# Level 1 mixing: Toeplitz columns as the moving side of the convolution, on eight array tiles, with the result turned back

## The chip, the cores and the metric

The kernel runs on one core of a Trainium2 chip as one program of 21,671 profiled instructions. The metric is the device time of one execution in microseconds. Before the change three runs took 1116.35, 1116.97 and 1122.05 us; the median is 1116.97.

## The reference

The program computes eight residual blocks over x of shape 32 x 64 x 128 (2048 tokens, 128 channels), an attention and a feed-forward block at each of four levels. The change lies in the attention block of level 1. There, after a sparse attention has given each token a context vector, two FiLM projections modulate the normalised input, and a state-space layer (S4D) mixes along the 64 positions of a sequence, each channel with a causal kernel K of its own:

```
def s4d(x, log_dt, A_re, A_im, C_re, C_im, D_skip):
    ...
    K = 2.0 * jnp.einsum('dn,dnl->dl', dC, powers).real
    n = 2 * L
    Kf = jnp.fft.rfft(K, n=n, axis=-1)
    xf = jnp.fft.rfft(x, n=n, axis=1)
    y = jnp.fft.irfft(xf * Kf.T[None], n=n, axis=1)[:, :L]
    return y + x * D_skip
```

For channel d this is y[n] = sum over m <= n of K[d, n - m] x[m], a 64 x 64 lower triangular Toeplitz matrix of its own for each of the 128 channels, applied to 32 sequences. The result is scaled by scale_out (one FiLM half, per token and channel), the other half and the normalised input z are added, and the sum is what the layer norm of the following feed-forward part reads.

## The kernel before

The 2048 tokens lie as 16 tiles of 128 tokens: partition p of tile t holds token 128 t + p, so the upper and the lower 64 partitions of a tile are two different sequences. NC = 4 groups of TC = 4 tiles are worked on together. The program is a row of stages; each opens its own scratch tiles and semaphores, writes one instruction list per engine by hand, and ends with a barrier over all engines (`Scratch.__exit__`). Inside a stage, order is what is written, and engines meet at counted semaphores.

The stage of this case is `stage_l1_mix` (line 1525). Ahead of it, `stage_l1_attention` has written two things that it reads: `film.mod` [128, 16, 128], the modulated input (token in tile, tile, channel), and `toeplitz.matrix` [128, 64, 128], built by 64 DMAs of line 1519: row m (once for each half of the partitions), output position n, channel d. In both the channel is the innermost index, so one channel's values lie 512 bytes apart.

The engines' lists in the stage:

- TensorE first computes FiLM's output projection (`film_out`, line 1548): four groups of four matmuls, each 128 tokens by 256 columns (scale and shift), into two alternating halves of the PSUM tile `p_film`. A group waits until VectorE has emptied its half two groups earlier. It then waits for the Toeplitz DMAs and does the convolution (`convolved`, line 1556) in four blocks of 32 channels. For each channel and each half there is one matmul: the Toeplitz matrix of that channel (64 x 64) is the stationary side, the channel's 16 tile columns of `film.mod` are the moving side. The result `p_y` [128, 128, 16] has tokens on partitions, as the later steps want them. The upper half uses one 64 x 64 tile of the array, the lower half the one diagonally across.
- ScalarE writes z, the normalised input, tile by tile (line 1570, 16 activations), and signals after each group of four.
- GpSimd adds one broadcast row to each group of z (line 1579).
- VectorE finishes scale_out (line 1588) and z (line 1591) group by group. Then, for each block of 32 channels, it multiplies `p_y` by scale_out (line 1596), and adds z into `text.data` (line 1599). The statistics of the result (lines 1602 and 1606) close the stage.

Of the kernel before, what the change touches and what calls it, by code (L numbers as in the profile page):

```python
# [704 lines left out]
class S4dKernel:  # L705
# [7 lines left out]
    ROWS = 8  # L713
# [811 lines left out]
def stage_l1_mix(core, film, toeplitz, text):  # L1525


    nc = core.nc
    BLOCK = D // NC
    with Scratch(core, "l1m") as s:  # L1530
        scale_out, z = s.sb("scale_out", [P, NT, D]), text.data
        scaled = s.sb("scaled", [P, 2, NT, BLOCK])
        stats = s.sb("stats", [P, NT, 6])
        minus = s.sb("minus", [P, NT])
        p_y = s.ps("p_y", [P, D, NT])
        p_film = s.ps("p_film", [P, 2, TC, 2 * D])
        minus_ready, film_done, out_ready, z_ready, z_offset, conv_done, scaled_ready, stored, stats_ready = s.sems_of(
            "minus_ready film_done out_ready z_ready z_offset conv_done scaled_ready stored stats_ready")

        with nc.Block() as block:  # L1540
            @block.tensor
            def _(pe):
                def film_out(c):
                    if c >= 2:
                        pe.wait_ge(out_ready, 2 * (c - 1))
                    for i in range(TC):
                        t = c * TC + i
                        last = pe.matmul(p_film[:, c % 2, i, :], film.film_ctxT[:, t * P:(t + 1) * P],
                                         film.weights_out[:].rearrange("p n d -> p (n d)"), start=True, stop=True)
                    last.then_inc(film_done, 1)  # L1550

                def convolved(b):
                    for d in range(b * BLOCK, (b + 1) * BLOCK):
                        for half in range(2):
                            rows = slice(half * S, (half + 1) * S)
                            last = pe.matmul(p_y[rows, d, :], toeplitz.matrix[rows, :, d], film.mod[rows, :, d], start=True, stop=True)
                    last.then_inc(conv_done, 1)

                for c in range(NC):
                    film_out(c)  # L1560
                for loaded in toeplitz.loaded:
                    pe.wait_ge(loaded, 16 * S // toeplitz.GROUPS)
                for b in range(NC):
                    convolved(b)

            @block.scalar
            def _(act):
                act.wait_ge(minus_ready, 1)
                for t in range(NT):
                    last = act.activation(z[:, t, :], core.x[:, t, :], ACT.Identity, bias=minus[:, t:t + 1], scale=core.rstd[:, t:t + 1])  # L1570
                    if t % TC == TC - 1:
                        last.then_inc(z_ready, 1)

            @block.gpsimd
            def _(pool):
# [6 lines left out]
            @block.vector  # L1582
            def _(dve):
                dve.scalar_tensor_tensor(minus[:], core.mv[:, :, 0], -1.0, core.rstd[:], ALU.mult, ALU.mult).then_inc(minus_ready, 1)
                for c in range(NC):
                    at = slice(c * TC, (c + 1) * TC)
                    dve.wait_ge(film_done, c + 1)
                    dve.tensor_tensor(scale_out[:, at, :], p_film[:, c % 2, :, 0:D], wide(film.spread[:, 0, :].unsqueeze(1), [P, TC, D]),
                                      ALU.add).then_inc(out_ready, 1)
                    dve.wait_ge(z_offset, c + 1)  # L1590
                    dve.tensor_tensor(z[:, at, :], z[:, at, :], p_film[:, c % 2, :, D:2 * D], ALU.add).then_inc(out_ready, 1)
                for b in range(NC):
                    ds = slice(b * BLOCK, (b + 1) * BLOCK)
                    dve.wait_ge(conv_done, b + 1)
                    dve.wait_ge(out_ready, 2 * NC)
                    dve.tensor_tensor(scaled[:, b % 2, :, :], p_y[:, ds, :].rearrange("p d t -> p t d"), scale_out[:, :, ds], ALU.mult)\
                        .then_inc(scaled_ready, 1)
                    dve.wait_ge(scaled_ready, b + 1)
                    dve.tensor_tensor(text.data[:, :, ds], scaled[:, b % 2, :, :], z[:, :, ds], ALU.add).then_inc(stored, 1)
                dve.wait_ge(stored, NC)  # L1600
                for t in range(NT):
                    last = dve.bn_stats(stats[:, t, :], text.data[:, t, :])
                last.then_inc(stats_ready, 1)
                dve.wait_ge(stats_ready, 1)
                for t in range(NT):
                    last = dve.bn_aggr(text.mv[:, t, :], stats[:, t, :])
                last.then_inc(stats_ready, 1)
                dve.wait_ge(stats_ready, 2)
# [1570 lines left out]
BLOCK = 16  # L3179
# [580 lines left out]
```

## Time and profile before

| what | value |
|---|---|
| median of three runs | 1116.97 us |
| the profiled execution: its own time and span | span 1116.9 us (it is one of the runs of 1116.35 to 1122.05 us) |
| TensorE matmul busy | 752.8 us, 67% |
| TensorE weight load busy | 553.6 us, 50% |
| VectorE busy | 760.6 us, 68% |
| ScalarE busy | 404.8 us, 36% |
| GpSimd busy | 380.6 us, 34% |
| convolution of the mixing stage (line 1556) | 28.4 us of TensorE, 512 passes |
| FiLM projection of the same stage (line 1548) | 9.1 us of TensorE, 32 passes |

No engine is busy all the time, so the shares of the whole span say little: each stage has a limit of its own. PE is TensorE's matmuls, PEld its weight loads, DVE VectorE, ACT ScalarE, POOL GpSimd. Every float32 matmul shows as two MATMUL records and two LDWEIGHTS records, so 256 matmuls are x512. Matmuls are pipelined; a record's length includes the way through the array, and the distance between starts tells the pace. `l_text` in the rows is `text.data`, which also holds z; `l_mod` is `film.mod`. A row of a timeline merges equal neighbours: its length runs from the first start to the last end.

### The profile page before, as it was taken

To read this page: it belongs to the slowest core of one execution; us is meant where nothing else is said; L and a number is where in the kernel's file an instruction comes from. 1 tells how busy PE (TensorE), PEld (TensorE's weight loads), DVE (VectorE), ACT (ScalarE), POOL (GpSimd) and SP (SyncE) were. 2 spreads that over 40 slices of the span, in tenths; PEclk is the share of its full clock that TensorE was granted. 3 is DMA by queue.
4 is the path that set the end of the run, shared out by engine and by line. 5 is a ranking of instruction groups with operands and counts; after the bars stand their busy time and mean duration, and the time that the engine had idled before them with its cause. 6 is when DMAs were issued, how large, how long until landed. Compare 5 with 4: busy or idle time off the path is not lost. (4 is left out here: it accounts for less than half of the span.)

```text
span 1116.9 us, 21671 instructions
## 1 busy us (share of the span) xinstructions
PE 752.8 (67%) x7873; PEld 553.6 (50%) x7883; DVE 760.6 (68%) x2393; ACT 404.8 (36%) x775; POOL 380.6 (34%) x478
## 2 busy tenths in 40 slices
PE   4787488466666958353799655439799999951232
PEld 2565244245454936331798434225678787730111
DVE  4789568699994247555588357674356787859985
ACT  3688543243333044231223242415254444420121
POOL 3554699333334041057244100010022222214454
PEclk9899699555555669555899959759799999975555
DMA  8500000011100050011644200000000000000000
GB/s 306 186 2 2 1 1 1 5 56 54 42 1 1 2 88 6 1 57 48 196 162 155 90 1 1 1 0 1 1 2 3 3 2 3 2 1 1 9 10 19
DMA packets 23419, 42.56 MB, mean 38 GB/s; under 512 B 2658, under 2 KB 13507, under 8 KB 22580
## 3 DMA queue, kind: packets, MB, share of 16 engines
q1 hardware_dynamic: 21044, 36.50, 9.9%
q0 software_dynamic: 2272, 4.69, 1.3%
q8 instruction: 64, 1.05, 0.4%
q14 instruction: 39, 0.32, 0.1%
HBM read 22.56 MB, written 8.40 MB: 28 GB/s over the span
## 5 line engine op out<-in xcount | busy, mean ns | idle before, releaser
L3061 POOL TENSOR_TENSOR l3x_probs<-l3x_E,l3x_inv 128x1024 f32<-128x1024 f32 x16 | 30.9, 1933 | 98.9 <-DVE l3x_inv L3103 98.9
L2054 POOL DMA_INDIRECT moe_replies<-l1gb_inbox x39 | 37.7, 967 | 56.8 <-DVE l1gb_inbox L2203 52.2
L362 ACT ACT_TABLE_LOAD x8 | 10.3, 1283 | 114.8 <-PEq L151 114.8
L2154 ACT ACTIVATE l1gb_hidden<-l1gb_hidden 128x512 f32<-128x512 f32 x39 | 24.6, 630 | 74.9 <-DVE l1gb_hidden L2189 70.6
L2100 PE MATMUL l1gb_p_h<-l1gb_xT,l1gb_w_now 128*128 128x128 f32 x312 | 44.6, 288 | 6.1 <-issue 5.0
L680 POOL TENSOR_TENSOR l0x_kspread<-l0x_kT,l0x_groupmask 128x512 f32<-128x512 f32 x32 | 32.7, 1042 | 44.7 <-ACT l0x_kT L604 44.6
L963 PE MATMUL l0f_p_h<-l0f_hpad,l0f_taps 128*128 128x512 f32 x96 | 43.2, 596 | 3.3 <-DVE l0f_hpad L1025 3.2
L3089 DVE TENSOR_REDUCE l3x_top<-l3x_p_s 128x8 f32<-128x512 f32 x32 | 20.6, 686 | 35.9 <-PE l3x_p_s L2932 35.9
L2100 PEld LDWEIGHTS l1gb_p_h<-l1gb_xT,l1gb_w_now 128*128 128x128 f32 x312 | 39.5, 198 | 10.2 <-issue 9.3
L3522 PE MATMUL l3fb_p_h<-identity_bf,l3fb_hq 128*128 128x128 bf16 x64 | 8.3, 310 | 52.7 <-DVE l3fb_hq L3401 49.6
L3387 POOL TENSOR_TENSOR l3fb_h_a<-l3fb_h_a,l3fb_h_big 128x512 f32<-128x512 f32 x16 | 22.6, 1434 | 58.3 <-DVE l3fb_h_big L3381 58.3
L2109 PE MATMUL l1gb_p_y<-params_l1w,l1gb_hidden 128*128 x312 | 41.1, 275 | 0.8 <-ACT l1gb_hidden L2154 0.8
L3067 POOL TENSOR_TENSOR l3x_xb<-x,out_bias_l_bo 128x128 f32<-128x128 f32 x16 | 7.3, 456 | 99.9 <-DVE x L3120 99.9
L2189 DVE TENSOR_TENSOR l1gb_hidden<-l1gb_p_h,params_l1g 128x512 f32<-128x512 f32 x39 | 26.8, 688 | 19.0 <-issue 11.8
L2109 PEld LDWEIGHTS l1gb_p_y<-params_l1w,l1gb_hidden 128*128 128x128 f32 x312 | 37.9, 192 | 0.9 <-issue 0.9
L2050 POOL DMA_INDIRECT moe_slots<-l1g_rows,l1g_slot_of x32 | 34.9, 1091 | 10.0 <-issue 10.0
L1310 DVE MATCH_REPLACE8 l1a_left<-l1a_best,l1a_left 128x64 f32<-128x64 f32 x192 | 38.0, 209 | 0.0
L2912 PE MATMUL l3x_p_qk<-ctxT,params_l3x 96*128 96x128 f32 x256 | 33.9, 289 | 3.8 <-PEq L151 3.8
L3522 PEld LDWEIGHTS l3fb_p_h<-identity_bf,l3fb_hq 128*128 128x128 bf16 x64 | 6.2, 140 | 58.6 <-DVE l3fb_hq L3401 58.6
L2921 PE MATMUL l3x_p_qk<-l3x_xnT,params_l3x 128*128 128x128 f32 x256 | 34.5, 291 | 0.6 <-ACT l3x_xnT L3005 0.6
L2912 PEld LDWEIGHTS l3x_p_qk<-ctxT,params_l3x 96*128 96x128 f32 x256 | 32.5, 206 | 3.9 <-issue 3.9
L2971 PE MATMUL l3x_p_t<-params_l3x,l3x_oT 128*64 128x128 f32 x256 | 33.0, 285 | 1.9 <-DVE l3x_oT L3115 1.9
(696 smaller groups left out, 2439.5 us busy)
## 6 DMA issues: line engine op xcount, KB each, us to landing
l1gb_w_now<-params_l1w SPq DMA_DIRECT2D x39, 256.0 KB, 2.6
params_l1w<-in_l1w SPq DMA_DIRECT2D x2, 2048.0 KB, 11.9
l_toeplitz<-s4d_lags SPq DMA_DIRECT2D x64, 64.0 KB
moe_slots<-l1f_blank SPq DMA_DIRECT2D x1, 2535.0 KB, 15.8
l1gb_inbox<-moe_slots SPq DMA_DIRECT2D x9, 260.0 KB, 4.7
params_l3x<-in_l3x SPq DMA_DIRECT2D x1, 2048.0 KB, 22.2
l1g_rows<-moe_replies SPq DMA_DIRECT2D x8, 256.0 KB, 5.6
params_l2x<-in_l2x SPq DMA_DIRECT2D x1, 1028.5 KB, 15.9
```

What stands on the lines that cost most here:

```text
L680: pool.tensor_tensor(kspread[:, b, :, :], wide(kT[:, b * S:(b + 1) * S].unsqueeze(1), [P, HG, S]), wide(groupmask[:].unsqueeze(2), [P, HG, ...
L963: last = pe.matmul(p_h[:, k, :].rearrange("p (b n) -> p b n", n=S), taps[:, 3 * k + side, :], hpad[:, k, :, side:side + S], start=(side == ...
L1310: last = dve.match_replace(left[:, h, :], best[:, r, h, :], src[:, h, :], TAKEN)
L2050: pool.indirect_dma_start(moe.slots[:, :], bass.IndirectOffsetOnAxis(slot_of[:, k, t:t + 1], 0), rows[:, t, k, :], None).then_inc(scattere ...
L2054: pool.indirect_dma_start(moe.replies[:, :], bass.IndirectOffsetOnAxis(inbox[:, j, D:D + 1].bitcast(I32), 0), outbox[:, j, :], None).then_ ...
L2100: last = pe.matmul(p_h[j % 2][:, k * P:(k + 1) * P], w1_now[j % AHEAD][:, k * P:(k + 1) * P], xT[j % 2][:], start=True, stop=True)
L2109: last = pe.matmul(p_y[j % 2][:, 0:D], g[j % 2][:, k * P:(k + 1) * P], w2[:, bass.ds(e * F + k * P, P)], start=(k == 0), stop=(k == K - 1))
L2189: dve.tensor_tensor(blocks(h[j % 2]), blocks(p_h[j % 2]), wide(w("b1")[:, bass.ds(e * K, K)].unsqueeze(2), [P, K, P]), ALU.add).then_inc(h ...
L2912: last = pe.matmul(p_qk[:, j, :], w("Wk", DC)[:, j * P:(j + 1) * P], core.ctxT[0:DC, t * P:(t + 1) * P], start=True, stop=True)
L2921: last = pe.matmul(p_qk[:, j, :], w("Wq")[:, j * P:(j + 1) * P], xnT[:], start=True, stop=True)
L2971: last = pe.matmul(p_t[b * S:(b + 1) * S, 0, :], oT[:, b, j, :], wo[b][:, j * D:(j + 1) * D], start=(j == 0), stop=(j == J - 1))
L3061: pool.tensor_tensor(Pn[:], E[:], wide(inv[:].rearrange("p a j -> p j a").unsqueeze(3), [P, J, 2, S]), ALU.mult)\
```

## The change

The convolution's two operands change places. The 16 tile columns of `film.mod` for one channel become the stationary side (64 x 16), the channel's Toeplitz matrix becomes the moving side (64 x 64). A result then has tiles on 16 partitions and positions along the columns. Eight array tiles of 64 rows by 32 columns are used in turn: two halves, and four groups (`QUADS`) of 32 channels that go to partitions 0, 32, 64 and 96. A block b is now 8 channels out of each of the four groups. Since its result lies turned, three steps are new: ScalarE copies a block out of PSUM into `lines` (`keep`, two copies of 128 x 512), TensorE transposes it in eight 128 x 128 pieces (`turn`), and VectorE multiplies the transposed result, reading it with a step of 128 columns. As 16 of each 32 partitions are never written, VectorE clears `p_conv` once at the start.

Room: the blocks alternate between two PSUM places, of which the second is `p_film`'s halves, so block 1 waits until all of FiLM's output has been used; the second `lines` place is the storage of `film_ctxT`, which FiLM's projection has read by then. Block 0 is put between FiLM's second and third group on TensorE, and its copies ahead of the last four z activations on ScalarE.

```diff
-    BLOCK = D // NC
+    QUADS, ROWS = 4, 32
+    PER = D // QUADS
+    BLOCK = PER // NC
...
-        scaled = s.sb("scaled", [P, 2, NT, BLOCK])
+        spent = film.film_ctxT[:, 0:BLOCK * P].rearrange("p (i h n) -> p i h n", i=BLOCK, h=2)
+        lines = [s.sb("lines", [P, BLOCK, 2, S])[:], spent]
...
-        p_y = s.ps("p_y", [P, D, NT])
...
+        p_conv, p_turned = s.ps("p_conv", [P, 2, BLOCK, S]), s.ps("p_turned", [P, BLOCK, P])
...
+        conv_room = [p_conv, p_film[:, 0, :, :].rearrange("p i n -> p (i n)").rearrange("p (h i n) -> p h i n", h=2, i=BLOCK)]
+        turn_room = [p_turned, p_film[:, 1, :, :].rearrange("p i n -> p (i n)").rearrange("p (i n) -> p i n", i=BLOCK)]
...
                 def convolved(b):
-                    for d in range(b * BLOCK, (b + 1) * BLOCK):
+                    if b == 0:
+                        pe.wait_ge(blanked, 1)
+                    elif b == 1:
+                        pe.wait_ge(out_ready, 2 * NC)
+                    else:
+                        pe.wait_ge(lines_ready, 2 * (b - 1))
+                    for i in range(BLOCK):
                         for half in range(2):
                             rows = slice(half * S, (half + 1) * S)
-                            last = pe.matmul(p_y[rows, d, :], toeplitz.matrix[rows, :, d], film.mod[rows, :, d], start=True, stop=True)
+                            for q in range(QUADS):
+                                d = q * PER + b * BLOCK + i
+                                last = pe.matmul(conv_room[b % 2][q * ROWS:q * ROWS + NT, half, i, :], film.mod[rows, :, d],
+                                                 toeplitz.matrix[rows, :, d], start=True, stop=True)
                     last.then_inc(conv_done, 1)
+                def turn(b):
+                    pe.wait_ge(lines_ready, 2 * b + 2)
+                    if b >= 2:
+                        pe.wait_ge(scaled_ready, b - 1)
+                    for i in range(BLOCK):
+                        last = pe.transpose(turn_room[b % 2][:, i, :], lines[b % 2][:, i, :, :].rearrange("p h n -> p (h n)"), core.ident[:])
+                    last.then_inc(turned, 1)
...
+                def keep(b):
+                    act.wait_ge(conv_done, b + 1)
+                    if b >= 2:
+                        act.wait_ge(turned, b - 1)
+                    for half in range(2):
+                        act.copy(lines[b % 2][:, :, half, :], conv_room[b % 2][:, half, :, :]).then_inc(lines_ready, 1)
...
+                dve.memset(p_conv[:], 0.0).then_inc(blanked, 1)
...
                 for b in range(NC):
...
+                    dve.wait_ge(turned, b + 1)
+                    by_token = turn_room[b % 2].rearrange("p i (g t) -> p t g i", g=QUADS)[:, 0:NT, :, :]
+                    dve.tensor_tensor(channels(scale_out[:], b), by_token, channels(scale_out[:], b), ALU.mult).then_inc(scaled_ready, 1)
                     dve.wait_ge(scaled_ready, b + 1)
-                    dve.tensor_tensor(text.data[:, :, ds], scaled[:, b % 2, :, :], z[:, :, ds], ALU.add).then_inc(stored, 1)
+                    dve.tensor_tensor(channels(text.data[:], b), channels(scale_out[:], b), channels(z[:], b), ALU.add).then_inc(stored, 1)
```

TensorE's list before, from the last instructions of the stage ahead (`l1a`) to the first of the next one (`l1f`); `l1m` names this stage's tiles, `l1m_p_y` the convolution's result.

```order
L1485 MATMUL l1a_p_film<-l_film_weights,l_film_ctxT 128x256
L1199 UNCONDITIONAL_BRANCH
L1541 UNCONDITIONAL_BRANCH
L1548 MATMUL l1m_p_film<-l_film_weights_out,l_film_ctxT 128x256 x16
L1556 MATMUL l1m_p_y<-l_mod,l_toeplitz 64x16 x256
L1540 UNCONDITIONAL_BRANCH
L1650 UNCONDITIONAL_BRANCH
L1809 MATMUL l1f_p_count<-moe_lower,ones 128x40
```

The convolution is one run of 256 behind all of FiLM's matmuls.

And TensorE's list now, from FiLM's first two groups (x8) to block 2's convolution; `l1m_p_film` with 16x64 or `identity` beside it is the second PSUM place, and `l_film_ctxT` there is the second `lines` place.

```order
L1558 MATMUL l1m_p_film<-l_film_weights_out,l_film_ctxT 128x256 x8
L1574 MATMUL l1m_p_conv<-l_toeplitz,l_mod 16x64 x64
L1558 MATMUL l1m_p_film<-l_film_weights_out,l_film_ctxT 128x256 x8
L1583 MATMUL l1m_p_turned<-identity,l1m_lines 128x128 x8
L1574 MATMUL l1m_p_film<-l_toeplitz,l_mod 16x64 x64
L1583 MATMUL l1m_p_film<-identity,l_film_ctxT 128x128 x8
L1574 MATMUL l1m_p_conv<-l_toeplitz,l_mod 16x64 x64
```

The one run of 256 has become four of 64 with eight transposes behind each; the first stands ahead of FiLM's last two groups, the others have a block's transposes ahead of them in the queue.

ScalarE's list in the stage now; before, it was the 16 activations of z (line 1570 there, 1602 here) and nothing else.

```order
L1602 ACTIVATE l_text<-x,l1m_minus,x_rstd 128x128 x12
L1610 COPY l1m_lines<-l1m_p_conv 128x8x64 x2
L1602 ACTIVATE l_text<-x,l1m_minus,x_rstd 128x128 x4
L1610 COPY l_film_ctxT<-l1m_p_film 128x8x64 x2
L1610 COPY l1m_lines<-l1m_p_conv 128x8x64 x2
L1610 COPY l_film_ctxT<-l1m_p_film 128x8x64 x2
```

Block 0's two copies stand ahead of the last four activations, so these wait for block 0's convolution.

## Rows read from the trace of the kernel before

**Rows 1.** Tile l1m_p_y: count, duration ns min/median/max, first and last start.

```profile
...
L1556 PE MATMUL l1m_p_y<-l_mod,l_toeplitz x512: 257/267/279, 363.6 to 391.7; 64*64 64x16 f32 x171
L1596 DVE TENSOR_TENSOR l1m_scaled<-l1m_p_y,l1m_scale_out x4: 690/690/692, 370.9 to 392.0; 128x512 f32<-128x512 f32 x4
...
  DVE l1m_scaled L1596: 22.8, 4
...
```

**Rows 2.** Timeline 352 to 366 us: start us, length us, engine, line, operation, count.

```profile
...
354.60 0.17 DVE L1584 SCALAR_TENSOR_TENSOR l1m_minus<-x_mean_var,x_rstd 128x16 f32<-128x16 f32 x1 [4.66 <-PEq L151]
354.60 9.11 PE L1548 MATMUL l1m_p_film<-l_film_weights_out,l_film_ctxT 128*128 128x256 f32 x32 [3.32 <-PEq L151]
354.81 6.26 ACT L1570 ACTIVATE l_text<-x,l1m_minus,x_rstd 128x128 f32<-128x128 f32 x16 [3.07 <-DVE l1m_minus L1584]
...
358.39 0.69 DVE L1588 TENSOR_TENSOR l1m_scale_out<-l1m_p_film,l_film_spread 128x512 f32<-128x512 f32 x1 [3.62 <-PE l1m_p_film L1548]
...
359.61 1.27 POOL L1579 TENSOR_TENSOR l_text<-l_text,l_film_spread 128x512 f32<-128x512 f32 x1 [0.27 <-ACT l_text L1570]
360.29 0.69 DVE L1588 TENSOR_TENSOR l1m_scale_out<-l1m_p_film,l_film_spread 128x512 f32<-128x512 f32 x1 [0.62 <-PE l1m_p_film L1548]
...
363.64 2.60 PE L1556 MATMUL l1m_p_y<-l_mod,l_toeplitz 64*64 64x16 f32 x44
...
364.36 0.68 DVE L1591 TENSOR_TENSOR l_text<-l_text,l1m_p_film 128x512 f32<-128x512 f32 x1
```

**Rows 3.** Windows: length; PE, PEld, DVE, ACT, POOL busy (records); clock; DMA share; GB/s.

```profile
...
371.00:378.00 7.00, 7.00 (x132) 7.00 (x130) 1.34 (x3) 0.00 (x0) 0.00 (x0) 0.50 0.01 2
...
```

**Rows 4.** Timeline 384 to 410 us, the end of the stage and the next.

```profile
...
392.05 0.69 DVE L1596 TENSOR_TENSOR l1m_scaled<-l1m_p_y,l1m_scale_out 128x512 f32<-128x512 f32 x1 [5.63 <-PE l1m_p_y L1556]
392.77 0.69 DVE L1599 TENSOR_TENSOR l_text<-l1m_scaled,l_text 128x512 f32<-128x512 f32 x1
393.50 3.19 DVE L1602 BATCH_NORM_STATS2 l1m_stats<-l_text 128x6 f32<-128x128 f32 x16
...
398.84 1.28 ACT L362 ACT_TABLE_LOAD   x1 [37.77 <-PEq L151]
...
400.97 1.65 ACT L315 ACTIVATE l1f_l_text_xn<-l_text,f_l_text_minus_mean_rstd,l_text_rstd 128x128 f32<-128x128 f32 x4 [0.53 <-DVE f_l_text_minus_mean_rstd L305]
...
```

**Rows 5.** Windows of line 1556 alone: PE busy, PEld busy, clock, DMA share, GB/s.

```profile
...
364.00:368.00 4.00, 4.00 (x78) 4.00 (x76) 1.00 0.01 4
372.00:376.00 4.00, 4.00 (x78) 4.00 (x76) 0.50 0.01 4
...
```

**Rows 6.** Timelines of TensorE with small tiles, at 814, 306 and 62 us.

```profile
814.14 1.16 PE L2932 MATMUL l3x_p_s<-l3x_kT,l3x_qT 64*64 64x64 f32 x64 [0.26 <-ACT l3x_qT L3019]
...
306.25 0.53 PE L1222 MATMUL l1a_p_scores<-l1a_kT,l1a_qT 32*64 32x64 f32 x16 [1.06 <-DVE l1a_score L1296]
...
61.99 0.63 PE L500 MATMUL l0x_p_o<-l0x_PT,l0x_vblock 128*32 128x64 f32 x32
```

**Rows 7.** Windows, columns of Rows 3: the clock in rows 6 and 9.

```profile
...
461.40:463.40 2.00, 1.95 (x9) 1.56 (x9) 2.00 (x9) 0.76 (x2) 0.00 (x0) 0.50 0.00 0
31.90:33.10 1.20, 1.20 (x12) 1.12 (x11) 1.17 (x2) 0.60 (x3) 0.73 (x1) 1.00 0.98 410
814.10:815.30 1.20, 1.16 (x65) 1.09 (x65) 0.53 (x2) 0.90 (x1) 0.48 (x1) 1.00 0.00 0
306.20:306.80 0.60, 0.55 (x17) 0.43 (x17) 0.57 (x4) 0.07 (x1) 0.36 (x1) 0.50 0.00 0
...
```

**Rows 8.** Timeline of ScalarE, 26 to 27.5 us: a pair of copies.

```profile
...
26.08 1.07 ACT L632 COPY l0x_PT<-l0x_p_probsT 128x512 f32<-128x512 f32 x2 [1.08 <-PE l0x_p_probsT L481]
...
```

**Rows 9.** Timelines of TensorE at 461 and 32 us: eight transposes each.

```profile
461.45 2.05 PE L1880 MATMUL l1ga_p_x<-identity,l1g_rows 128*128 128x128 f32 x8 [17.81 <-DVE l1g_rows L1950]
...
31.95 1.04 PE L481 MATMUL l0x_p_probsT<-identity,l0x_E 128*128 128x128 f32 x8
```

**Rows 10.** Lines of VectorE, 0 to 40 us: busy us, mean ns, idle before.

```profile
...
L229 DVE MEMSET ctxT<- 1x2048 f32 x1 | 1.8, 1765 | 1.3 <-PEq L3752 1.3
...
```

More of the change, by code:

```diff
@@ L1557, in convolved @@
                     last.then_inc(conv_done, 1)
-                for c in range(NC):
-                    film_out(c)
+                def turn(b):
[5 more added lines that the diff above has]
+                    last.then_inc(turned, 1)
@@ L1561, in _ @@
+                film_out(0)
+                film_out(1)
                 for loaded in toeplitz.loaded:
                     pe.wait_ge(loaded, 16 * S // toeplitz.GROUPS)
-                for b in range(NC):
+                convolved(0)
+                film_out(2)
+                film_out(3)
+                turn(0)
+                for b in range(1, NC):
                     convolved(b)
+                    turn(b)
             @block.scalar
             def _(act):
-                act.wait_ge(minus_ready, 1)
@@ L1569, in _, with offset @@
[L1569 to L1572, printed above, removed]
+                def offset(c):
+                    for t in range(c * TC, (c + 1) * TC):
+                        last = act.activation(z[:, t, :], core.x[:, t, :], ACT.Identity, bias=minus[:, t:t + 1], scale=core.rstd[:, t:t + 1])
+                    last.then_inc(z_ready, 1)
@@ new lines, in keep @@
+                def keep(b):
[4 more added lines that the diff above has]
+                        act.copy(lines[b % 2][:, :, half, :], conv_room[b % 2][:, half, :, :]).then_inc(lines_ready, 1)
+                act.wait_ge(minus_ready, 1)
+                for c in range(NC - 1):
+                    offset(c)
+                keep(0)
+                offset(NC - 1)
@@ L1574, in _ @@
+                for b in range(1, NC):
+                    keep(b)
             @block.gpsimd
@@ L1591, in _ @@
                     dve.tensor_tensor(z[:, at, :], z[:, at, :], p_film[:, c % 2, :, D:2 * D], ALU.add).then_inc(out_ready, 1)
+                dve.wait_ge(out_ready, 2 * NC)
                 for b in range(NC):
[L1593 to L1597, printed above, removed]
+                    dve.wait_ge(turned, b + 1)
+                    by_token = turn_room[b % 2].rearrange("p i (g t) -> p t g i", g=QUADS)[:, 0:NT, :, :]
+                    dve.tensor_tensor(channels(scale_out[:], b), by_token, channels(scale_out[:], b), ALU.mult).then_inc(scaled_ready, 1)
                     dve.wait_ge(scaled_ready, b + 1)
-                    dve.tensor_tensor(text.data[:, :, ds], scaled[:, b % 2, :, :], z[:, :, ds], ALU.add).then_inc(stored, 1)
+                    dve.tensor_tensor(channels(text.data[:], b), channels(scale_out[:], b), channels(z[:], b), ALU.add).then_inc(stored, 1)
                 dve.wait_ge(stored, NC)
```

6 lines of the change are left out of this document (4 added, 2 removed).

## The prediction

> **What bounds the kernel now.** I read the tile view of the convolution's result first, then the timeline around it, then busy time by stretch, and last small matmuls elsewhere in the trace that resemble the new ones. The tile view [rows 1] shows 512 recorded passes for the 256 matmuls of line 1556 (two each), from 363.6 to 391.7 us, and VectorE waiting for them four times, 22.8 us in all. The timeline [rows 2] shows that FiLM's 16 matmuls, ScalarE's 16 activations, GpSimd's and VectorE's first additions are over by 365.04 (364.36 + 0.68). From then on TensorE is alone: between 371 and 378 us it is busy 7.00 of 7.00, VectorE 1.34, ScalarE and GpSimd 0.00 [rows 3]. The last block's two VectorE instructions end at 393.46 (392.77 + 0.69), statistics follow, and the next stage's first work is at 398.84 [rows 4]. A barrier stands on both sides of the stage, so what the stage loses or gains moves everything behind it.
>
> What sets the pace of these passes? 28.1 us over 511 steps is 55 ns a pass. The two halves use two different array tiles, so a round of two passes takes 110 ns. The pace is the same at either clock: 78 passes are seen in 4 us at a granted clock of 1.00 and 78 at 0.50 [rows 5]. So the array's clock does not set it. A pass loads 64 stationary columns that lie 512 bytes apart (one channel of the Toeplitz tile) and streams 16 columns. The score matmuls of line 2932 load and stream 64 columns that lie side by side: 64 passes on four tiles, 16 rounds, in 1.16 us [rows 6], at most 73 ns a round with both ends counted, at full clock [rows 7]. I read the 110 ns as the price of stepping through 64 stationary columns, 1.7 ns each, with the 16 streamed ones beside it.
>
> The Trainium skill ("Advanced Engine Details and Errata", section "SBUF Cachelines") says that accesses which land in a new 16-byte line each time pay a penalty. Rows 5 agree in direction. By that rule the streamed Toeplitz column pays too, and a round of 110 ns holds; without it a round would be 73 ns at most, and the sum below 2.4 us lower.
>
> **The change part by part.** Removed: the 28.4 us of TensorE in rows 1. Added: the same 256 matmuls with roles swapped (16 stationary columns, 64 streamed, both 512 bytes apart) on eight tiles, 32 transposes, eight ScalarE copies, one VectorE clear. Call R the time of a round in which each of eight tiles does one pass; there are 512/8 = 64 rounds, 16 in each of four blocks.
>
> R is not in this trace. Below: side by side columns, 73 ns. Above: if the four column tiles of a half, which read the same 64 partitions, took turns, each at today's 110 ns, R is 440 ns; the same end results if the 110 ns belongs to the 16 streamed columns (6.9 ns each, 64 of them). I take 110 ns, since the nearest row is the same 64 elements at the same step, only as the other operand. Two rows say that the tiles run together: eight tiles of 32 rows do 16 passes in 0.53 us at half clock, and four column tiles over the same 128 partitions do 32 passes in 0.63 us [rows 6, 7]. In both the columns lie side by side.
>
> Block 0 now stands between FiLM's second and third group. The second group's result reached VectorE at 360.29 [rows 2], so block 0 starts about 360.3. 16 rounds of 0.11 are 1.76, and the last pass needs about 0.3 (median 267 ns in rows 1): 362.35. ScalarE copies it out in two instructions; such a pair took 1.07 [rows 8], with 0.1 for the signal: 363.5. Here the added wait bites: ScalarE's last four activations of z are queued behind these copies. Four took 1.65 [rows 4], then GpSimd's 1.27, then VectorE's 0.68 [rows 2]: all of z and scale_out are ready at 367.1 instead of 365.04. Block 1 waits for exactly that, since it writes over FiLM's room. FiLM's groups 2 and 3 (3.4 us today, from about 360.2 to 363.64) and block 0's transposes lie under this chain.
>
> Blocks 1 to 3 do not overlap. TensorE's queue is convolution, transposes, convolution, and the transposes wait for ScalarE's copies, so the next block's convolution stands behind them although its own room is free. One block: 1.76 + 0.3, signal 0.1, copies 1.07, signal 0.1, then eight transposes. Eight took 2.05 at half clock and 1.04 at full clock [rows 7, 9]; their last run-out overlaps, so the next block starts some 1.75 or 0.85 after the first. I take half clock, which today's stage has from 371 on [rows 3]: 5.08 us a block. Block 3 starts at 367.1 + 2 x 5.08 = 377.3, its transposes end at 377.3 + 1.76 + 0.3 + 0.1 + 1.07 + 0.1 + 2.05 = 382.7, and two VectorE instructions of 0.69 [rows 1, 4] end the stage's chain at 384.1. Before it was 393.46: 9.4 us less. At full clock throughout the end is 381.3, 12.2 us less.
>
> The Trainium skill ("TensorEngine Tiling (Array Packing)", section "PSUM Bottleneck") warns that tiling speeds TensorE up and leaves the copy out of PSUM as the limit, and advises ScalarE and VectorE together. Here 1.07 us of copies stand against 1.76 of convolution, one after the other. Were a block's copies split over both engines, the sum would be some 2 us lower (0.5 for each of four blocks).
>
> Costed at nothing: the clear of 1024 columns, about 0.9 us by the 1.77 for 2048 columns [rows 10], between 354.8 and VectorE's first FiLM addition at 358.39 [rows 2]; without that cover block 0 would start up to 0.9 later, but it starts at 360.3. The VectorE products read PSUM with a step of 512 bytes, today's with 64 bytes take 690 ns, and today's FiLM additions, which do not step, 678 [rows 1, 2]: the step is almost free; the next step up could cost up to another 0.7, of which only the last block's shows. The copies write in runs of 64, between 1.07 and perhaps 1.4 a pair: 1.3 us over four blocks at most. Changes of tile shape, eight of them, stand beside the 0.3 us of today's one between 363.3 and 363.64 [rows 2]; most of that is the wait for the last FiLM pass, and I allow 0 to 1 us in all.
>
> The profiled execution's span is 1116.9, the median of the runs 1116.97, so span and time are the same to 0.1 and nothing lies around it: 1116.9 - 9.4 = 1107.5.
>
> **The rivals.**
> First, the streams share: the column tiles of a half read the same 64 partitions, and stepping reads go two at a time. R is 0.22, 64 x 0.11 = 7.0 us come back, 1114.5. For it: nothing here has more than two stepped streams on one partition (one stationary, one moving). Against: those two show no slowing, and four side by side streams run together [rows 6].
> Second, slower: they go one at a time. R is 0.44, 21.1 us come back, 1107.5 + 21.1 = 1128.6. Eight tiles would then do nothing that two did not, and copies and transposes come on top. It decides from R = 0.11 + 9.4/64 = 0.257 upward. For it: the upper reading of the 110 ns above. Against: 6.9 ns for a column has no like in the trace.
> Third, better than forecast: the clock stays at 1.00 through the stage, as it does at 364 to 368 [rows 5], and R falls towards 0.073: 12.2 + 2.4 us, 1102.3.
> That the gain is given back later I hold unlikely, since a barrier follows; the granted clock of later stages may fall otherwise by a microsecond or so.
>
> **How the numbers follow.** Forecast with its third variant 0.62, of which 0.05 lie below 1103.5; its own range is 1103.5 to 1111.4. Streams shared to a degree, R from 0.17 to 0.34: 0.21. One at a time or nearly: 0.17. 0.5% is 5.6 us, about what a measurement of this kernel can tell from no change: 1111.4 to 1122.6. Faster needs a gain over 5.6, R below 0.17: 0.62. Within: 0.21, R between 0.17 and 0.34. Slower: 0.17. The range goes from 1103.5 up to 1123, which leaves out 0.05 below and some 0.16 above.
>
> **What would show it.** In the changed profile: the conv passes of a block 16 rounds long, 1.8 us from first to last start (1.0 to 1.2: third rival; 3.5: first; 7: second). Eight starts close together and then a gap. z complete near 367.1, and the last VectorE addition ending near 384. TensorE idle about 1.2 us in each block, ended by ScalarE's copy. The prediction is wrong if a round is above 0.17 us, if the transposes take over 2.1 us a block, or if the stage ends as said and the total does not follow.

## The result

The changed kernel took 1103.75 us, the median of 4 runs (1103.25 to 1104.0), against 1118.56 us, the median of 4 runs (1116.35 to 1122.05), for the kernel before. The ratio is 0.9858, 95% interval 0.9828 to 0.9887. The forecast was 1107.5 us. A later and longer comparison gave a smaller gain (0.9904, 0.9879 to 0.9929, below): the first four runs lie at the low edge of what the changed kernel does.

The profiled execution of the changed kernel has a span of 1101.9 us and took 1103.66, so 1.76 us lie outside the span.

The view of the line with the new convolution (columns: instructions, then the shortest, median and longest in ns, then first and last start) answers to the tile view of before [rows 1]:

```profile
L1574 PE MATMUL l1m_p_conv<-l_toeplitz,l_mod x256: 297/331/335, 358.7 to 373.2; 64*16 64x64 f32 x128
L1574 PE MATMUL l1m_p_film<-l_toeplitz,l_mod x256: 296/332/335, 366.2 to 378.0; 64*16 64x64 f32 x128
...
who waited for it (us, times):
  ACT l_film_ctxT L1610: 8.7, 2
  ACT l1m_lines L1610: 6.8, 2
```

The reader is to see two tiles of 256 recorded passes (blocks 0 and 2, blocks 1 and 3), over at 378.3 instead of 392.0, and that it is now ScalarE's copies, and no longer VectorE, that wait for the passes. The timeline of block 0 and of the chain behind it (start, duration, engine, line, count):

```profile
358.68 2.53 PE L1574 MATMUL l1m_p_conv<-l_toeplitz,l_mod 64*16 64x64 f32 x128
...
361.31 1.07 ACT L1610 COPY l1m_lines<-l1m_p_conv 128x512 f32<-128x512 f32 x2 [3.04 <-PE l1m_p_conv L1574]
362.26 1.65 ACT L1602 ACTIVATE l_text<-x,l1m_minus,x_rstd 128x128 f32<-128x128 f32 x4
...
363.99 1.27 POOL L1625 TENSOR_TENSOR l_text<-l_text,l_film_spread 128x512 f32<-128x512 f32 x1 [4.27 <-ACT l_text L1602]
...
365.50 0.68 DVE L1638 TENSOR_TENSOR l_text<-l_text,l1m_p_film 128x512 f32<-128x512 f32 x1
```

It is the chain that the prediction drew: copies before ScalarE's last four activations, then GpSimd, then VectorE, at 366.18 the release of block 1. The last block and the end of the stage, in the same view, which answers to [rows 4]:

```profile
374.78 1.09 PE L1583 MATMUL l1m_p_turned<-identity,l1m_lines 128*128 128x128 f32 x8 [1.23 <-ACT l1m_lines L1610]
...
375.80 2.53 PE L1574 MATMUL l1m_p_film<-l_toeplitz,l_mod 64*16 64x64 f32 x128
...
378.44 1.07 ACT L1610 COPY l_film_ctxT<-l1m_p_film 128x512 f32<-128x512 f32 x2 [3.71 <-PE l1m_p_film L1574]
...
379.57 1.09 PE L1583 MATMUL l1m_p_film<-identity,l_film_ctxT 128*128 128x128 f32 x8 [1.23 <-ACT l_film_ctxT L1610]
380.70 0.69 DVE L1643 TENSOR_TENSOR l1m_scale_out<-l1m_p_film,l1m_scale_out 128x512 f32<-128x512 f32 x1 [3.28 <-PE l1m_p_film L1583]
381.42 0.69 DVE L1645 TENSOR_TENSOR l_text<-l1m_scale_out,l_text 128x512 f32<-128x512 f32 x1
```

The last addition ends at 382.11; before, at 393.46 [rows 4]. Convolutions start at 366.23, 371.01 and 375.80: 4.78 us a block. Busy time by stretch (length of the stretch; busy time and count of TensorE's passes, its weight loads, VectorE, ScalarE, GpSimd; then the granted clock), which answers to [rows 3]:

```profile
367.00:371.00 4.00, 2.78 (x108) 2.28 (x88) 0.74 (x1) 1.07 (x2) 0.00 (x0) 1.00 0.01 4
371.00:375.00 4.00, 2.77 (x131) 2.40 (x131) 1.47 (x2) 1.07 (x2) 0.00 (x0) 1.00 0.02 4
375.00:379.00 4.00, 3.33 (x136) 2.81 (x134) 1.47 (x2) 0.56 (x2) 0.00 (x0) 1.00 0.02 4
```

In before, TensorE was busy without a pause and was granted 1.00 (2.4 GHz) at 364 to 368 and 0.50 (1.2 GHz) at 372 to 376 [rows 5]. Now it is busy 2.8 of 4 us, pauses for the copies, and keeps 1.00 until the transposes are over. Experiments seven and ten say more on whether the pauses are the reason.

**Where the 15 us come from.** The spans are 1116.86 and 1101.94, 14.9 apart. The stage, from its first FiLM pass to the next stage's first work, takes 34.2 us instead of 44.3: 10.1. Another 1.3 us are gone before the stage begins (353.31 instead of 354.57), where both kernels do the same, and 0.6 between the stage and the cross-attention of level 3. The last 3.0 lie in that cross-attention, 600 us later, in code that the change does not touch. Its output projection in before and, below it, in the changed kernel:

```profile
979.78 3.68 PE L2941 MATMUL l3x_p_o<-params_l3x,ctxT 96*64 96x512 f32 x8 [1.33 <-DVE l3x_oT L3115]
```

```profile
968.21 1.94 PE L2987 MATMUL l3x_p_o<-params_l3x,ctxT 96*64 96x512 f32 x8 [1.34 <-DVE l3x_oT L3161]
```

Eight equal passes take twice as long in before, whose granted clock there (980 to 987) is 0.53. Whether that belongs to the change is asked below.

### The profile page after: what moved, and what is told of

Read it like the earlier page. It is cut to its first block and busy times, and to the rows that moved or that the text cites. A ratio compares the mean times of both kernels' runs of the same rounds, so it can differ in the third digit from the quotient of the medians.

```text
span 1101.9 us, 21745 instructions
## 1 busy us (share of the span) xinstructions
PE 732.1 (66%) x7905; PEld 535.0 (49%) x7915; DVE 761.7 (69%) x2394; ACT 408.9 (37%) x783; POOL 380.7 (35%) x478
```

## The experiments

Two questions. What sets the 145 ns of a round (eight passes, 2.20 us from the first start to the last of a block's 128), where 110 were forecast? And how much of the 15 us is the change's? "Round" is read from the starts of the passes; "conv to statistics" is the time from the first pass of the convolution to the first statistics instruction, 29.86 us in before and 23.47 in the changed kernel. In the experiments where columns are taken side by side, or left out, the sums are other sums; the amount of work per pass is told in each.

**One: the streamed columns side by side.**

```diff
-  toeplitz.matrix[rows, :, d], start=True, stop=True)
+  toeplitz.matrix[rows, d // 2, (d % 2) * S:(d % 2 + 1) * S], start=True, stop=True)
```

> The streamed 64 columns are taken side by side from the Toeplitz tile instead of 512 bytes apart (so the convolution multiplies by other numbers than the reference does); stationary columns stay stepped. The changed kernel's round of eight passes is 145 ns (2.32 us from first to last start of a block's 16 rounds). Theory C, the eight tiles draw on a common supply of stepped reads per half (4 tiles x 80 elements in 145 ns): what is left is 4 x 16 stepped elements, so the round falls to 56 to 65 ns and a block's passes to 1.2 us with their ends. Theory S, in one tile the load of 16 stepped columns and the stream of 64 follow each other: 27 + 55 + 8, a round of about 90 ns, 1.7 us a block. Theory I, the round is set by the issue of sixteen instructions: 145 ns as before, 2.5 us a block.

```profile
358.47 1.51 PE L1574 MATMUL l1m_p_conv<-l_toeplitz,l_mod 64*16 64x64 f32 x128
```

A block's passes start within 1.30 us instead of 2.20, a round of 55 to 150 ns, 81 on average (the last block needs 1.52, since one of its rounds takes 0.29 us); conv to statistics 19.42; 1103.2 us in its one run. The step of 512 bytes in the streamed columns is what costs. That instruction issue alone sets 145 ns falls: the same 128 passes go out in 1.30 us. Theory C has the direction, but its 56 to 65 ns were too low; seven looks for the floor.

**Two: the stationary columns side by side.**

```diff
-  film.mod[rows, :, d],
+  film.mod[rows, d // 8, (d % 8) * NT:(d % 8 + 1) * NT],
```

> The 16 stationary columns are taken side by side instead of 512 bytes apart (other numbers than the reference's); the streamed 64 stay stepped. Theory C: 4 x 64 stepped elements and little else, 116 to 125 ns a round, 2.2 us a block with its ends. Theory S: 110 + 13 + 8, about 130 ns. Theory I: 145 ns. If the streams alone set the pace at the 1.7 ns an element that the kernel before shows for its loads, 110 ns.

```profile
357.45 2.54 PE L1574 MATMUL l1m_p_conv<-l_toeplitz,l_mod 64*16 64x64 f32 x128
```

Nothing moves: 2.21 us, 146 ns a round, conv to statistics 23.52, 1105.83 us. Stepping through 16 stationary columns is hidden beside the streams. Theory C's 116 to 125 ns did not come out: the stationary elements do not draw on what the streams share. Theory I names the 145 ns that were measured, but one has ruled it out.

**Three: both side by side.** The two edits above together.

> Both operands side by side (other numbers than the reference's). Theory C and theory S: 56 to 75 ns a round, as four tiles show in the level 3 scores. Theory I: 145 ns, 2.5 us a block. It gives the floor of a round on eight tiles.

```profile
358.93 1.43 PE L1574 MATMUL l1m_p_conv<-l_toeplitz,l_mod 64*16 64x64 f32 x128
```

1.21 us, 76 ns a round, conv to statistics 18.86, 1101.82 us. Little more than the streamed side alone gives.

**Four: two column tiles of each half instead of four.** The passes of four channels go to two tiles of 32 columns, two after each other on each (half of the results are written over).

```diff
-  conv_room[b % 2][q * ROWS:q * ROWS + NT, half, i, :], film.mod[rows, :, d],
+  conv_room[b % 2][(q % 2) * ROWS:(q % 2) * ROWS + NT, half, i, :], film.mod[rows, :, d],
```

> The same 256 stepped matmuls go to two column tiles for each half instead of four, so two of the four channel groups overwrite the other two's place and their results are left out; a round is then four passes, and a block has 32 rounds. Theory C, a common supply: four passes need half the elements of eight, so the round falls until one tile's own stream sets it, 110 ns; a block's passes take about 3.5 us. Theory S, each tile by itself: a round stays 145 ns, a block's passes take 4.65 us. If the four tiles had taken turns all along, a block would stay at 2.5 us.

```profile
359.71 3.71 PE L1574 MATMUL l1m_p_conv<-l_toeplitz,l_mod 64*16 64x64 f32 x128
```

Four passes take exactly 110 ns now, so eight take 220, and a block 3.43 us from first to last start; conv to statistics 28.73, 1118.5 us. So a tile's stepped stream costs 1.72 ns an element (110 / 64) where two run on the same 64 partitions. Had these two only shared the pace that four get (256 elements in 145 ns), they would need 73 ns; so the 110 is the limit of each tile, and the two do not hinder each other. Four do: they need 145 ns where 110 would be free of any hindrance. Both halves worked in every run, so whether the four tiles of a half or all eight share the limit is not shown. The prediction's price for one stream was right, and its assumption that four on a half run as freely as one was not.

**Five and six: the old form, with one side at a time side by side.** Was the 110 ns of the old round the stationary side's, as the prediction read it?

```diff
   five:
-  toeplitz.matrix[rows, :, d],
+  toeplitz.matrix[rows, d // 2, (d % 2) * S:(d % 2 + 1) * S],
   six:
-  film.mod[rows, :, d], start=True, stop=True)
+  film.mod[rows, d // 8, (d % 8) * NT:(d % 8 + 1) * NT], start=True, stop=True)
```

> The old form again, with the 64 stationary Toeplitz columns of a pass taken side by side (they are then other numbers of the same tile, so the sums are other sums); the 16 streamed columns stay 512 bytes apart. In the old form a round of two passes took 110 ns. If that was the price of stepping through 64 stationary columns (the prediction's reading), a round falls to some 40 to 73 ns (four passes that load and stream 64 columns side by side took at most 73), the 256 rounds of the stage to 10 to 19 us instead of 28, and the whole run becomes some 9 to 18 us shorter, as short as the changed kernel. If the 110 ns belonged to the 16 stepped streamed columns, the round stays at 110 ns and the time where it was.

> The old form again, with the 16 streamed columns of a pass taken side by side (other numbers of the same tile), the 64 stationary Toeplitz columns still 512 bytes apart. If the 110 ns of a round is the stationary side's (the prediction's reading), nothing moves: 110 ns a round, 28 us of passes, the time of the kernel before. If it is the streamed side's, the round falls to 73 ns or less and the time by 9 us or more.

Five by stretch (columns as above):

```profile
360.00:364.00 4.00, 4.00 (x144) 4.00 (x142) 1.44 (x3) 0.00 (x0) 0.00 (x0) 1.00 0.02 4
...
372.00:376.00 4.00, 4.00 (x80) 4.00 (x78) 0.00 (x0) 0.00 (x0) 0.00 (x0) 0.50 0.00 0
```

At a granted clock of 1.00 a round of two passes falls from 110 to 58 ns (by starts; the counts of the view take in passes that reach over an edge). At 0.50 it is 107. Six stays at 110 ns throughout, as its row shows when read beside rows 1:

```profile
L1556 PE MATMUL l1m_p_y<-l_mod,l_toeplitz x512: 257/267/280, 362.5 to 390.6; 64*64 64x16 f32 x171
```

Five: conv to statistics 24.89, 5.0 us less than before, 1111.11 us; six: 29.87 and 1120.88, beside one run of the kernel before of 1114.27. So the stepped stationary side it was, and six bears that out in full. But five gained 5.0 us in the stage where 9 to 18 were expected, and this shows a gap in the prediction's argument. It read "the same pace at either clock" as proof that the clock does not set the pace. At 0.50 the clock alone would have given 107 ns; the step gives 110; the two limits happen to lie side by side, and an equal pace could not tell them apart.

**Seven: 16 of the 64 streamed columns**, still stepped; three quarters of the sums are left out.

```diff
-  conv_room[b % 2][q * ROWS:q * ROWS + NT, half, i, :], film.mod[rows, :, d],
-  toeplitz.matrix[rows, :, d], start=True, stop=True)
+  conv_room[b % 2][q * ROWS:q * ROWS + NT, half, i, 0:NT], film.mod[rows, :, d],
+  toeplitz.matrix[rows, 0:NT, d], start=True, stop=True)
```

> The changed kernel with only the first 16 of a channel's 64 Toeplitz columns streamed, still 512 bytes apart (three quarters of the sums are left out); stationary side, tiles, order and copies as they are. If the four column tiles of a half share one supply of stepped elements (256 elements in 145 ns), a round now streams 64 elements a half, 36 ns by that price, and something else sets the pace: between 36 and the 76 to 81 ns that a round took with the columns side by side; a block's passes start within 0.6 to 1.3 us instead of 2.2. If a round's price were a fixed one for each of eight passes and not for the elements, it stays at 145 ns. If stepping is costed by element but each tile for itself (1.72 ns each), 16 elements take 28 ns and the outcome reads as in the first case: this run alone doesn't part those two.

```profile
358.84 1.29 PE L1574 MATMUL l1m_p_conv<-l_toeplitz,l_mod 64*16 64x16 f32 x128
```

1.10 us from first to last start (1.37 in the last block, where one round takes 0.36 us), 65 to 69 ns in most rounds; conv to statistics 19.46, 1103.99 us. A quarter of the stream gives half of the round: the price goes with the elements down to a floor of some 67 ns for eight passes. The floor is the same in block 2, which had a granted clock of 0.50 from 367.4 to 370.8. What sets it was not tried.

**Eight and nine: both kernels once more, with more rounds.**

> The kernel before, profiled once more and timed against itself: a control. The changed kernel is 15.0 us shorter by its span, but its mixing stage only 10.1 us; 3.0 us lie in the level 3 attention (201.3 against 198.2 us), whose last 7 us ran at half clock in the profile of before. Theory P, the granted clock there falls now one way, now the other, whatever the kernel: this second profile shows 198 us in some runs and the spread of before's own runs (1116 to 1122 us) is made of such stretches. Theory Q, the level 3 stage is slow in the kernel before always and fast in the changed one: 201.3 us again. The ratio should be 1.000 either way, with single runs between 1115 and 1122.

> The changed kernel once more, timed in five rounds. Theory P: its runs too should sometimes carry the 3 us, so some lie at 1106 to 1107, and the ratio to before moves towards the stage's own 10.1 us, 0.990. Theory Q: all runs at 1103 to 1104 and a ratio of 0.986. In its profile the mixing stage is 28.8 us from FiLM's first pass to the last product, at full clock.

The kernel before against itself: 1119.94 us median of 12 runs (1114.34 to 1122.8), ratio 1.0009 (0.999 to 1.0029). The changed kernel: 1107.32 us median of 6 runs (1103.92 to 1111.48), ratio 0.9904 (0.9879 to 0.9929) against 17 runs of before with a median of 1118.25. Over these 29 runs of before the mean is 1118.95, over the changed kernel's six and its first four 1105.98: 13.0 us apart, with a standard error of 1.0 from their spreads of 2.5 and 2.9. The first four runs of the changed kernel spread over 0.75 us; six later ones over 7.6. The stage's 10.1 us lie 2.8 standard errors below that, 13.1 with the cross-attention's 3.0 lie on it, and all 15 of the first pair of profiles lie two above. Neither theory came out whole: before showed 201.2 us again (Q), but the changed kernel's runs reach 1111.5 (P), although its second profile shows 198.2.

Is the cross-attention's part the change's? The profiles of both kernels and of all experiments, side by side (us; the numbers are those of the experiments, ten to twelve below; the cross-attention is measured from the end of the statistics ahead of it to the next stage's first work):

| kernel | conv to statistics | level 3's cross-attention | span |
|---|---|---|---|
| before | 29.86 | 201.27 | 1116.9 |
| before again (eight) | 29.86 | 201.16 | 1118.4 |
| six | 29.87 | 201.23 | 1119.1 |
| five | 24.89 | 201.18 | 1109.3 |
| four | 28.73 | 201.67 | 1116.8 |
| changed | 23.47 | 198.24 | 1101.9 |
| changed again (nine) | 23.48 | 198.22 | 1102.2 |
| two | 23.52 | 198.29 | 1104.1 |
| one | 19.42 | 198.23 | 1101.5 |
| seven | 19.46 | 198.25 | 1102.3 |
| three | 18.86 | 198.24 | 1100.1 |
| ten | 20.79 | 198.23 | 1106.1 |
| eleven | 19.17 | 198.20 | 1104.3 |
| twelve | 19.21 | 201.66 | 1102.7 |

The convolution's stretch repeats to 0.01 us. The cross-attention has two lengths, 3 us apart. All four profiles of the old form have the long one, eight of the ten of the new form the short one, but four and twelve, also of the new form, the long one. So it is not fixed by the form; a part of it may go with the change, and how it would is open.

**Ten: the blocks overlap.** TensorE convolves block b before it turns block b-1, so that ScalarE's copies lie beside the next convolution.

```diff
-  for b in range(1, NC):
+  convolved(1)
+  for b in range(2, NC):
       convolved(b)
-      turn(b)
+      turn(b - 1)
+  turn(NC - 1)
```

> TensorE's list changed: the next block's convolution stands ahead of a block's transposes, so it runs while ScalarE copies. If the 1.2 us that TensorE idles in each of blocks 1 to 3, and its wait behind them, are the only cost, then of 4.8 us a block some 3.3 us stay (2.4 convolution and 0.9 transposes) for two of three blocks, the last still shows its copies: the stage ends 3 to 4 us earlier, 1100 us. If the stage is bound otherwise (VectorE's 1.4 us a block, ScalarE's 1.1), also. If streaming during the copies slowed the copies, less than 2 us.

TensorE's timeline in blocks 1 and 2:

```profile
370.49 2.53 PE L1574 MATMUL l1m_p_film<-l_toeplitz,l_mod 64*16 64x64 f32 x128 [0.50 <-DVE l_text L1640]
372.79 0.99 PE L1574 MATMUL l1m_p_conv<-l_toeplitz,l_mod 64*16 64x64 f32 x35
374.01 1.94 PE L1574 MATMUL l1m_p_conv<-l_toeplitz,l_mod 64*16 64x64 f32 x93 [0.23 <-issue]
375.89 1.09 PE L1583 MATMUL l1m_p_film<-identity,l_film_ctxT 128*128 128x128 f32 x8
```

Block 2 follows block 1 at once; no idle time ended by ScalarE is left between them. Conv to statistics is 20.79, 2.7 less than the changed kernel, where 3 to 4 were expected; 1103.65 us median of 6 runs (1099.69 to 1107.82), ratio 0.9854 (0.983 to 0.9878). In the midst of block 2 TensorE stands for 0.23 us, and one round takes 0.68 us instead of 0.145, with no releaser in the timeline; in block 3 one takes 0.46.

TensorE has hardly a pause left, and yet it keeps its clock (columns as in the stretches above):

```profile
371.00:381.00 10.00, 9.59 (x384) 8.04 (x368) 2.40 (x5) 3.26 (x6) 0.00 (x0) 1.00 0.02 5
```

In seven, whose TensorE paused for the copies, the clock fell to 0.50 for 3.4 us. So the pauses alone do not explain why the changed stage was granted 1.00 to its end; what does is open.

**Eleven: overlap, and the Toeplitz tile laid channel by channel**, which takes the step out of the streamed columns. The result is the same.

```diff
-  self.matrix = sb("toeplitz", [P, S, D])
+  self.matrix = sb("toeplitz", [P, D, S])
...
-  src = self.lags[S - m:2 * S - m, :].rearrange("n d -> (n d)").partition_broadcast(2)
+  src = self.lags[:, S - m:2 * S - m].partition_broadcast(2)
...
-  toeplitz.matrix[rows, :, d], start=True, stop=True)
+  toeplitz.matrix[rows, d, :], start=True, stop=True)
```

> As the run with overlapping blocks, and the Toeplitz tile is laid out by channel, with the 64 positions side by side: the lags go to memory by channel and the 64 DMAs fetch runs of 256 bytes. The streamed columns then lie side by side as in the experiment that took a block's passes from 2.53 to 1.6 us with their ends: 0.9 us in block 0 and some 2 us in the others come on top of the overlap, the stage ends 6 to 8 us earlier than the changed kernel's, 1096 to 1098 us. Rival: the 64 DMAs with runs of 256 bytes take so long that the convolution waits for them; they have from 227 to 358 us, and in the changed kernel they need 77 us.

```profile
371.32 0.56 PE L1575 MATMUL l1m_p_conv<-l_toeplitz,l_mod 64*16 64x64 f32 x31
373.84 1.15 PE L1575 MATMUL l1m_p_conv<-l_toeplitz,l_mod 64*16 64x64 f32 x93 [1.95 <-issue]
374.92 1.09 PE L1584 MATMUL l1m_p_film<-identity,l_film_ctxT 128*128 128x128 f32 x8
375.94 0.44 PE L1575 MATMUL l1m_p_film<-l_toeplitz,l_mod 64*16 64x64 f32 x27
377.56 1.23 PE L1575 MATMUL l1m_p_film<-l_toeplitz,l_mod 64*16 64x64 f32 x101 [1.18 <-issue]
```

Conv to statistics 19.17; 1102.23 us median of 6 runs (1099.55 to 1106.01), ratio 0.9849 (0.9824 to 0.9873). The passes are fast, but TensorE stands for 1.95 and 1.18 us inside them and waits for nothing shown in the timeline. The stretch is 4.3 us shorter than the changed kernel's, where 6 to 8 were expected. The rival, late DMAs, is there in small: the convolution does not wait for them (their last packets start by 360 us, block 0 follows FiLM's second group at 363.47), but SyncE issues the last of them until 355.83, behind the last work of the stage ahead, and TensorE's wait at the barrier before the stage is 4.12 us instead of 3.32. That lies outside the stretch that is compared here; twelve has it too, 4.09.

**Twelve: the channel rows alone**, in the order of the changed kernel.

> The changed kernel with the Toeplitz tile laid channel by channel, so that a channel's 64 columns stand side by side, and the order of the changed kernel (no overlap of blocks). The same result. If the gaps of 1 to 2 us inside the passes of the version with both edits came from the overlap (short passes and transposes issued without a pause, TensorE short of instructions), they are gone here: 128 passes of a block start within 1.3 us as when only the streamed columns were taken side by side, the stage takes 27.7 us (that run's; the version with both took 28.65, the changed kernel 32.0), and the time is some 4 us below the changed kernel's: 1100 to 1103 by the runs so far. If the gaps came from the other layout or its DMAs, they are here too, and the stage takes 29 us or more.

```profile
365.05 1.52 PE L1575 MATMUL l1m_p_film<-l_toeplitz,l_mod 64*16 64x64 f32 x128 [0.51 <-DVE l_text L1639]
367.73 1.09 PE L1584 MATMUL l1m_p_film<-identity,l_film_ctxT 128*128 128x128 f32 x8 [1.16 <-ACT l_film_ctxT L1611]
368.75 1.51 PE L1575 MATMUL l1m_p_conv<-l_toeplitz,l_mod 64*16 64x64 f32 x128
371.44 1.09 PE L1584 MATMUL l1m_p_turned<-identity,l1m_lines 128*128 128x128 f32 x8 [1.17 <-ACT l1m_lines L1611]
```

The gaps are gone with the overlap, so they do not come from the new layout (small ones stand without overlap too, in the last blocks of one and seven): a block's 128 passes start within 1.30 us, a block takes 3.70. Conv to statistics is 19.21, as with both edits: in that version the gaps ate what the overlap gave. 1101.94 us median of 5 runs (1099.02 to 1104.47), ratio 0.9845 (0.9819 to 0.987), against 0.9904 (0.9879 to 0.9929) for the changed kernel in the longer of its two comparisons; the means are 1101.8 (5 runs) and 1106.0 (10). It has the lowest median of all, though ten and eleven lie within its interval. The stage up to the end of the first statistics was 29.1 us and not 27.7: FiLM before block 0 ran at a granted clock of 0.54 here, and at 0.71 in the run from which 27.7 was taken:

```profile
351.80:358.50 6.70, 6.67 (x16) 5.11 (x16) 2.37 (x4) 4.72 (x12) 3.79 (x3) 0.54 0.05 10
```

What holds TensorE up in ten and eleven is not settled, but the trace's DMA records bear on it. A queue named instruction moves 16 KB about once a block in every version, here in eleven (busy share of the 16 DMA engines in 40 slices from 371 to 375 us; then packets, MB and share):

```profile
DMA  0070000000000000000000000000000000000007
q8 instruction: 2, 0.03, 4.0%
```

These two transfers start at 371.26 and 374.91 and land at 372.54 and 376.17; TensorE goes on at 373.84 and 377.56, 1.30 and 1.39 us later. In ten the two long rounds end 1.38 and 1.44 us behind a landing, in seven's last block 1.60. In twelve the landings at 367.40 and 370.89 lie 1.35 and 1.57 us ahead of the next block's start, and no gap shows. That TensorE runs short of instructions there fits all of this; no run changed the supply, so it is not shown.

## Why the prediction was wrong, by its steps

The direction and the stage's gain came out: 9.4 us forecast, 10.1 measured. Two terms of that sum were mis-sized, the round and the clock; that they nearly cancel is luck. The step that failed for the time is the one that let nothing but "a microsecond or so" happen outside the stage: 4.9 us of the spans' 14.9 lie there. The prediction's own sign for it, that the stage ends as said and the total does not follow, came true. The measured 1103.75 is 0.25 us above the range's lower end, but as a ratio, 0.9858, it is below the 0.988 that 1103.5 makes of 1116.97. In the later comparison the ratio is 0.9904, inside the range and near the forecast's 0.9915, so how much of the 4.9 us comes back from run to run is open.

- **The round, R.** Forecast 110 ns, bounds 73 and 440; measured 145. A block's passes take 2.53 instead of 2.06, 1.9 us more over four blocks. The step that failed is the one that let four column tiles of a half run free because four tiles with columns side by side do: those rows [rows 6] show that the tiles run together, not that stepped reads do. The first rival (the streams share, two at a time, 220) had the sharing right and its degree too strong: by experiment four two streams are free, and four take 145 ns for 256 stepped elements.
- **The clock.** Forecast at 0.50 from the old stage [rows 3]; granted 1.00 from block 0 to the end. Transposes take 1.02 us instead of 1.75 to the next block (twice on the path) and 1.09 instead of 2.05 at the end: 2.4 us less. The old stage's clock was carried into a stage in which TensorE does something else. That its pauses for the copies keep the clock is not shown (ten kept 1.00 with hardly any, seven lost it for 3.4 us with them). The third rival had this half right, and its other half, R towards 73, wrong.
- **Block 0 and its chain.** Block 0 started 5.4 us after the stage's start, forecast 5.7; z was complete 7.50 us behind the start of block 0, forecast 6.8. Of the 0.7, 0.47 is the longer convolution; the rest is VectorE's last z addition, which stood behind its last scale_out addition.
- **A block.** 4.78 us, forecast 5.08: 0.47 more for the convolution, 0.73 less for the transposes. Copies 1.07, as said; two signals of about 0.1, as said.
- **Costed at nothing.** The clear took 0.91 and block 0 did not wait for it; VectorE's products 0.69 to 0.70, its additions up to 0.80; the copies in runs of 64 took 1.07. All held, but for 0.1 us in an addition.
- **The whole.** "Span and time are the same to 0.1 and nothing lies around it" was wrong by what the runs show: where both are on record, a profiled run's time is 1.7 to 1.8 us longer than its span. The same for the profile of before makes about 1118.6 and not the median of 1116.97; this is an estimate, as that run's own time is not on record. By parts: 1116.9 + 1.7 - 10.1 (stage) - 3.0 (cross-attention) - 1.3 (ahead of the stage) - 0.6 (between) = 1103.6. The forecast was 3.9 us above that: 0.7 of the stage and 4.9 outside it, less the 1.7. Of the 4.9, 3.0 go with the granted clock in the cross-attention; why it fell there in one kernel's profiles and not in most of the other's, and what the 1.3 and 0.6 are, is open.
- **Later stages "by a microsecond or so".** That was too small: the clock alone moves one later stage by 3 us, and the runs of either kernel spread over 7 us and more.

The runs bear on both rules that the prediction weighed. The Trainium skill's "Advanced Engine Details and Errata", section "SBUF Cachelines", names a penalty where each access lands in a new line: the runs agree for the side with 64 columns, streamed (145 to 81 ns) or stationary (110 to 58 at full clock), and show none for the side with 16 (146 and 110, unchanged). The Trainium skill's "TensorEngine Tiling (Array Packing)", section "PSUM Bottleneck", warns of the copy that tiling leaves: with it hidden, experiment ten gained 2.7 us of the 23.47. Splitting it over two engines was not tried.

## What to carry over

A price read from one stream holds for one: before it is multiplied by the tiles that run at once, look for a row in which as many of them read the same partitions in the same pattern. An equal pace at two clocks doesn't clear the clock, since another limit may lie beside it; and a stage's granted clock need not stay when the stage changes (0.50 became 1.00 here), so a changed stage needs both clocks in the sum. When two edits are each worth a few us, run each of them alone too: here one of the two, the layout of a tile, gave as much as both together.

## What the runs showed of the hardware

- A tile takes 64 stepped elements (512 bytes apart) in 110 ns, 1.72 ns each: as its stationary side in the kernel before, as its stream with two tiles on the same 64 partitions. Four tiles there need 145 ns for 256 elements. Side by side, eight passes take 76 to 81 ns on average.
- The load of 16 stepped stationary columns costs nothing beside such streams; that of 64 costs 110 ns a round and hides 16 stepped streamed ones.
- Eight passes of 16 streamed columns take 67 ns at either granted clock.
- With passes this short, and most of all without a pause between blocks, TensorE stands for 0.2 to 2 us with no releaser in the timeline; it goes on 1.3 to 1.6 us after a 16 KB transfer of the queue named instruction lands. The connection is not tested.
- The same code, level 3's cross-attention, takes 198.2 or 201.2 to 201.7 us, by whether the granted clock falls for some 7 us near its end.
